# Layer 1's key bias added to the scores instead of multiplied into the weights, with four small jobs moved between engines

## The chip, the cores and the metric

The kernel runs on one core of a Trainium2 chip. The metric is the device time of one execution in microseconds (us). The five engines run side by side, each in its own program order, and hand work over with semaphores: TensorE (PE in the rows; PEld is its weight load), VectorE (DVE), ScalarE (ACT), GpSimd (POOL), and SyncE (SP), which issues most DMAs. Matmul results land in PSUM; GpSimd works on SBUF only.

## The reference

Four residual layers over x of shape 8 x 256 x 256 (8 batches, 256 tokens, 256 features, 16 heads of 16), all in float32:

```python
x = x + cross_attention(x, f, seq_len)          # layer 0: masked keys and one "self" key for each query
x = x + sparse_or_dense_attention(x, u_prev)    # layer 1, below
x = x + x @ W[cat] + b[cat]                     # layer 2: one of 64 matrices for each batch
x = x + layer_norm(x + relu(x @ W1[lang] + b1[lang]) @ W2[lang] + b2[lang]) * gamma[lang] + beta[lang]   # layer 3

lam = 10 * exp(-5 * u_prev)                     # layer 1, one number for each batch
dense  = softmax(q @ k.T + lam * where(prior, 0, -1)) @ v
sparse = softmax over 32 listed keys of each query (with repeats, some masked) @ v
out = where(lam >= 1, sparse, dense) @ Wo + bo
```

A key that is listed c times in the sparse case has c times the weight exp(score), and a key that is not listed has none. So both cases are one softmax over all keys whose weights are multiplied by a factor (c, or exp(lam * (prior - 1))), or, the same thing, whose scores have the logarithm of the factor added before the exponential.

## The kernel before, in words

**Turns.** Batches go through a pipeline of ten turns, each of a phase X and a phase Y. In the X of turn i the 16 heads of batch i get their layer 0 row maxima, while batch i-2 gets its layer 1 exponentials and weighted sums; in between stand batch i-1's layer 0 output and layer 1 q and k. In Y, batch i-1 gets its layer 1 row maxima and batch i its layer 0 exponentials, while batch i-2 goes through layer 1's output, layers 2 and 3, and batch i+1 through layer 0's projections. Turns 2 to 6 are a hardware loop. Turn 8 has no layer 0 maxima in its X, turn 9 only the last batch's layer 1 sums and what follows them.

**Order.** Each phase has 26 numbered steps. Tables say in which step each engine does a head or a job: MAX_STEPS and EXP_STEPS for heads, SUM_STEPS for the four sums of four heads each (TensorE), COPY_STEPS for ScalarE's two copies of those sums, FILLS for what TensorE puts into the two work banks of PSUM, TAKES for who reads them out, SPLITS and STEP_OF for the rest. No scheduler stands behind: an engine does what its steps say, in that order, and waits.

**Scores.** q and k are split into three bfloat16 parts each (hi, mid, lo) and stacked, so that two bfloat16 matmuls of 128x256 give one head's scores. The split is a chain: ScalarE rounds hi (L733), another engine subtracts (rest, L358), ScalarE rounds mid (L737), the other engine subtracts again (lo, L364), and SyncE copies the parts into the stacks by DMA. For layer 0 the other engine is GpSimd, for layer 1 VectorE.

**Maxima.** TensorE scores a head into one of three banks (L544); VectorE reads it: one reduction in X (L942), in Y two custom instructions with a key bias (L949). After head 15 six small VectorE operations split the maxima (split_max, L962 to L972), TensorE transposes them (L665), ScalarE copies (L773) and issues a DMA into the q stack; the other attention's exponentials at the start of the next phase wait for this DMA.

**Exponentials.** TensorE scores a head into one of two banks (L556). In X, ahead of it, a 128x512 matmul (L554) adds -1e30 for keys not listed in the sparse case. ScalarE takes the exponential from PSUM into `weights` (L792). In X, VectorE (6 heads, L980) or GpSimd (10 heads, L1203) multiplies `weights` by `key_w` in place; turns 8 and 9 leave all 16 heads to VectorE. Then TensorE sums (L576), and ScalarE copies (L797).

**Other names.** l0_v, l0_self_v, l1_v and the like are projections of one batch, 8 matmuls each (L494, L502). `x_bo` and `x1_bo` are x and x1 with the output biases added (GpSimd, L1225, L1248). `x_b` and `x_beta` are layer 3's x with b2 and with beta added (GpSimd, L1252, L1253). `dense_w` is the dense factor's exponential (ScalarE, L831).

Of the kernel before, what the change touches and what calls it, by code (L numbers as in the profile page):

```python
# [66 lines left out]
FILLS = {"X": {"l0_out": 0, "l1_q": 1, "l1_k": 4, "priorT": 11, "countT": 14, "l0_v": 14, "l0_maxT": 18,  # L67
# [5 lines left out]

TAKES = {"X": {"l0_out": 0, "l1_q": 2, "l1_k": 4, "priorT": 11, "countT": 14, "l0_v": 16, "l0_maxT": 18,
# [8 lines left out]
EXP_STEPS = {"X": (0, 0, 1, 1, 2, 3, 3, 5, 5, 6, 7, 7, 7, 8, 9, 9),  # L83
             "Y": (0, 0, 2, 2, 3, 3, 4, 4, 5, 5, 6, 6, 7, 7, 9, 9)}

SUM_STEPS = {"X": (5, 13, 16, 17), "Y": (3, 5, 8, 11)}
COPY_STEPS = {"X": (13, 21), "Y": (6, 13)}

SPLIT_MAX = {"X": 16, "Y": 20}
SPLITS = {"X": (5, 7, 8, 11), "Y": (6, 6, 9, 12)}  # L90

STEP_OF = {"dense_w": 6, "key_w": 9, "x_bo": 14, "max_bias": 18, "self_wv": 22, "self_w": 23,
               "layer_norm": 24, "ln_end": 25}
WEIGH_LAG = 3

DVE_HEADS = (0, 1, 2, 3, 7, 11)

LAST_DVE_HEADS = tuple(range(H))


def dve_heads(turn):
    return LAST_DVE_HEADS if turn >= B else DVE_HEADS


def weighed_before(turn, by_dve):

    return sum(len(dve_heads(u)) if by_dve else H - len(dve_heads(u)) for u in range(2, turn))
# [1204 lines left out]
```

## Time and profile before

| | us |
|---|---|
| median of 3 runs | 635.87 |
| lowest, highest | 631.03, 639.63 |
| the profiled execution's own time | 634.76 |
| its span in the trace | 633.0 |
| TensorE, VectorE, ScalarE, GpSimd busy | 494.5, 462.1, 265.7, 214.6 |
| mean granted TensorE clock | 0.918 of 2.4 GHz |

The profile is of one execution. Busy times of an engine are summed over stages with different limits, so a stage is read by its own rows: a row of the timeline gives the start, the time from the first start to the last end of merged instructions, the engine, the line, the operation, output and inputs, how many were merged, and in brackets the idle time ahead of it and who ended it. Instructions of one engine overlap a little at their ends, so what a stream of them takes is read from start to start. The end of a matmul is modelled: two that follow each other 0.22 us apart can show 0.38 us each.

### The profile page before, as it was taken

The numbers are of one execution on the slowest core, as the hardware profiler recorded it, in microseconds if no ns is written. First come the engines' busy times: TensorE is split into PE (matmuls) and PEld (weight loads), VectorE is DVE, ScalarE is ACT, GpSimd is POOL, SyncE is SP. The second block draws the span as 40 slices with busy tenths as digits, with TensorE's granted clock in tenths as the row PEclk, the third lists the DMA queues.
The fourth block names the chain that finished last, engine by engine and source line by source line (L and its number), as shares of the span: only waits on it lengthen the run. The fifth ranks groups of instructions, "written<-read, shape, count | busy, mean of one in ns | idle before, by whom it ended". The sixth has DMA issues, their size and how long they took to land. (4 is left out here: it accounts for less than half of the span.)

```text
span 633.0 us, 11013 instructions
## 1 busy us (share of the span) xinstructions
PE 494.5 (78%) x3320; PEld 324.1 (51%) x3342; DVE 462.1 (73%) x1166; ACT 265.7 (42%) x490; POOL 214.6 (34%) x168
## 2 busy tenths in 40 slices
PE   4548686878798878997898779987988787848674
PEld 4415364555466545673566456654665445515242
DVE  5999277668669883989398947895698759459733
ACT  1204513815481447335553646264724462531430
POOL 9701200116623471428132833265223702000102
PEclk9858778988999999989999999899999989888787
DMA  5310313042303240314130522033022300230100
GB/s 173 100 35 2 92 42 103 2 125 61 104 10 94 84 115 2 100 36 138 28 100 18 122 62 76 26 100 101 25 76 67 102 2 3 67 100 1 50 20 17
DMA packets 48720, 40.80 MB, mean 64 GB/s; under 512 B 9395, under 2 KB 48692, under 8 KB 48692
## 3 DMA queue, kind: packets, MB, share of 16 engines
q1 hardware_dynamic: 47876, 40.06, 22.8%
q10 hardware_dynamic: 816, 0.39, 0.2%
q8 instruction: 14, 0.23, 0.2%
q14 instruction: 14, 0.11, 0.1%
HBM read 12.72 MB, written 2.10 MB: 23 GB/s over the span
## 5 line engine op out<-in xcount | busy, mean ns | idle before, releaser
L792 ACT ACTIVATE weights<-ps_exp 128x512 f32<-128x512 f32 x256 | 143.1, 600 | 103.7 <-PE ps_exp L556 98.5
L949 DVE CUSTOM_DVE_ANT_0 ps_max<-ps_max,max_bias 128x256 f32<-128x256 f32 x256 | 100.6, 457 | 84.7 <-PE ps_max L544 84.6
L1203 POOL TENSOR_TENSOR weights<-weights,key_w 128x512 f32<-128x512 f32 x60 | 102.2, 1734 | 75.2 <-ACT weights L792 75.2
L556 PE MATMUL ps_exp<-q_stack,k_stack 100*128 100x256 bf16 x512 | 98.7, 284 | 28.1 <-DMA q_stack<-maxT 19.9
L544 PE MATMUL ps_max<-k_stack,q_stack 97*128 97x256 bf16 x512 | 99.7, 291 | 25.2 <-DVE rowmax L942 11.7
L576 PE MATMUL ps_sum<-weights,vals 128*32 128x256 f32 x1024 | 70.0, 392 | 30.0 <-DVE weights L980 20.8
L942 DVE TENSOR_REDUCE rowmax<-ps_max 128x2 f32<-128x512 f32 x128 | 82.4, 683 | 14.0 <-PE ps_max L544 14.0
L544 PEld LDWEIGHTS ps_max<-k_stack,q_stack 97*128 97x128 bf16 x512 | 46.1, 101 | 60.4 <-DVE rowmax L942 23.9
L556 PEld LDWEIGHTS ps_exp<-q_stack,k_stack 100*128 100x128 bf16 x512 | 47.3, 101 | 54.8 <-issue 17.1
L980 DVE TENSOR_TENSOR weights<-weights,key_w 128x512 f32<-128x512 f32 x68 | 66.6, 1012 | 4.8 <-ACT weights L792 4.8
L576 PEld LDWEIGHTS ps_sum<-weights,vals 128*32 128x32 f32 x1024 | 28.1, 110 | 58.6 <-issue 22.9
L554 PE MATMUL ps_exp<-unlistedT,gate_exp 128*128 128x512 bf16 x106 | 44.2, 417 | 3.0 <-ACT weights L792 2.0
L358 POOL TENSOR_TENSOR rest<-qk,parts 128x1024 f32<-128x1024 f32 x8 | 17.1, 2132 | 85.2 <-ACT parts L733 85.2
L757 ACT ACTIVATE qk<-ps_work,b_heads 128x256 f32<-128x256 f32 x64 | 26.8, 471 | 35.6 <-PE ps_work L494 35.6
L502 PE MATMUL ps_work<-w,fT 128*128 128x256 f32 x128 | 36.7, 436 | 3.3 <-DVE x L1050 2.0
L494 PE MATMUL ps_work<-attnT,w 128*128 128x256 f32 x128 | 35.2, 424 | 3.1 <-DVE self_qk L1034 2.1
L949 DVE DVE_READ_ACCUMULATOR2_ANT rowmax<- 128x1 f32 x256 | 36.4, 142 | 0.0
L749 ACT ACTIVATE attnT<-ps_work 128x512 f32<-128x512 f32 x16 | 9.6, 598 | 62.7 <-PE ps_work L480 62.7
L1234 POOL TENSOR_TENSOR self_wv<-self_v,self_w 128x128 f32<-128x128 f32 x32 | 12.8, 432 | 62.9 <-ACT self_v L767 62.9
L1248 POOL TENSOR_TENSOR x_bo<-x1T,b_o 128x512 f32<-128x512 f32 x8 | 8.3, 1041 | 72.0 <-DVE x2T L1050 72.0
L1252 POOL TENSOR_TENSOR x_b<-x,ba 128x512 f32<-128x512 f32 x8 | 10.1, 1266 | 66.6 <-ACT x L749 66.6
L911 DVE SCALAR_TENSOR_TENSOR sums<-iota_k,idx_f,sums 128x256 f32<-128x256 f32 x62 | 30.3, 530 | 1.0
(138 smaller groups left out, 784.5 us busy)
## 6 DMA issues: line engine op xcount, KB each, us to landing
q_stack<-parts SPq DMA_DIRECT2D x96, 128.0 KB, 2.4
k_stack<-parts SPq DMA_DIRECT2D x96, 128.0 KB, 2.4
f_in<-in_fside_BxSxS SPq DMA_DIRECT2D x8, 256.0 KB, 4.1
...
```

The source lines that it names most:

```text
L494: last = mm(dst[:, blk * S:(blk + 1) * S], w[:, c, blk * P:(blk + 1) * P], srcT[:, c, :], start=(c == 0), stop=(c == ND - 1))
L502: last = mm(dst[:, k * D:(k + 1) * D], srcT[:, c, k * P:(k + 1) * P], w[:, c, :], start=(c == 0), stop=(c == ND - 1))
L544: last = mm(dst[:, k * S:(k + 1) * S], q_stack[layer][0:ROWS_MAX, at, k * P:(k + 1) * P], k_stack[layer][0:ROWS_MAX, at, :], start=True, s ...
L554: mm(dst, gate_exp[:], unlistedT[:].rearrange("p t s -> p (t s)"), start=True, stop=False)
L556: last = mm(dst[:, k * S:(k + 1) * S], k_stack[layer][0:ROWS_EXP, at, k * P:(k + 1) * P], q_stack[layer][0:ROWS_EXP, at, :], start=not lay ...
L576: last = mm(ps_sum[j * STRIP:(j + 1) * STRIP, (g % 2) * S:(g % 2 + 1) * S], vals[layer][:, k, e, :], weights[:, e % RING, k * S:(k + 1) * ...
L792: op(weights[:, e % RING, :], ps_exp[:, e % 2, :], ACT.Exp).then_inc(exp_done, 1)
L911: last = v.scalar_tensor_tensor(into[:, k, :], iota_k[:], idx_f[:, k, j:j + 1], so_far[:, k, :], ALU.is_equal, ALU.add)
L942: v.tensor_reduce(rowmax[0][:, :, slot(e):slot(e) + 1], ps_max[:, e % MAX_BANKS, :].rearrange("p (t s) -> p t s", t=NT), AX.X, ALU.max).th ...
L949: last = v.tensor_tensor_reduce(scores, scores, max_bias[:, k, :], 1.0, MAX_START, ALU.add, ALU.max, rowmax[1][:, k, slot(e):slot(e) + 1])
L980: v.tensor_tensor(wt, wt, key_w[:], ALU.mult).then_inc(weighted_dve, 1)
L1203: g.tensor_tensor(wt, wt, key_w[:], ALU.mult).then_inc(weighted_pool, 1)
```

## The change

Layer 1's factor becomes a bias. `key_bias` is made once a turn by two VectorE operations in Y (from the logarithm of the counts, made once by ScalarE, and from the prior); VectorE adds it to each head's scores on the way from PSUM to `weights`, and ScalarE takes the exponential from `weights`, in place. The 128x512 matmul (L554), both kinds of weighing and `dense_w` go. So in X the two score banks are freed by VectorE, no longer by ScalarE. Four moves go with it: the two output biases from GpSimd to ScalarE (two 128x256 activations in place of one 128x512 addition), b2 into the adapter's matmul as a 65th row of W2 against a row of ones (so `x_b` goes), layer 1's rest and lo from VectorE to GpSimd, at the start of its X, and all tables of steps are new.

```diff
-MAX_STEPS = {"X": (0, 1, 1, 1, 3, 4, 5, 5, 6, 7, 8, 8, 8, 10, 13, 13),
-             "Y": (3, 3, 4, 6, 6, 7, 7, 9, 10, 10, 12, 14, 15, 16, 18, 19)}
+MAX_STEPS = {"X": (0, 1, 1, 1, 3, 3, 4, 5, 6, 6, 7, 8, 8, 9, 12, 12),
+             "Y": (2, 3, 4, 5, 6, 6, 7, 9, 10, 11, 12, 14, 15, 16, 19, 20)}
-SUM_STEPS = {"X": (5, 13, 16, 17), "Y": (3, 5, 8, 11)}
-COPY_STEPS = {"X": (13, 21), "Y": (6, 13)}
+SUM_STEPS = {"X": (5, 12, 15, 18), "Y": (3, 5, 8, 11)}
+COPY_STEPS = {"X": (18, 19), "Y": (5, 12)}
...
             def score_keys(t, ph, layer, e):
-                wait(pe, exp_done, n)
+                if layer and e >= 2:
+                    wait(pe, biased, t.count(lambda i: biased_before(i) + e - 1))
...
-                if layer:
-                    mm(dst, gate_exp[:], unlistedT[:].rearrange("p t s -> p (t s)"), start=True, stop=False)
...
+                if layer:
+                    wait(act, biased, t.count(lambda i: biased_before(i) + e + 1))
+                    op(wt, wt, ACT.Exp).then_inc(exp_done, 1)
...
+                    if ph == "X" and t.runs("setup") and s == STEP_OF["logs"]:
+                        act.wait_ge(clipped, 1)
+                        op(list_bias[:], list_bias[:], ACT.Ln).then_inc(logs_ready, 1)
...
+            def add_bias(t, e):
+                before = lambda i: scored_before(EXP_PARTS, i, "X")
+                wait(dve, exp_scored, t.count(lambda i: before(i) + e + 1))
+                wait(dve, summed, t.count(lambda i: (before(i) + e - RING) // PER_GROUP + 1))
+                if e == 0:
+                    wait(dve, key_bias_ready, t.count(lambda i: i - 1))
+                v.tensor_tensor(weights[:, e % RING, :], ps_exp[:, e % 2, :], key_bias[:], ALU.add).then_inc(biased, 1)
...
+            def add_output_bias(to, src, layer, ready):
+                for c in range(ND):
+                    last = op(to[:, c, :], src[:, c, :], ACT.Identity, bias=b_o[:, layer, c:c + 1])
+                last.then_inc(ready, 1)
...
             def phase_x(t):
+                if t.runs("l0_rest"):
+                    split_rest(pool, g, t, 1, 1)
+                    split_lo(pool, g, t, 1, 1)
...
-                    g.tensor_tensor(x3_b[:], x3[:], over_tokens(ba2[:]), ALU.add).then_inc(x3_b_ready, 1)
```

VectorE in the last third of a steady X, before (L942 the row maxima, L980 a weighing, L358's partner L364 the lo part, L962 and on split_max):

```order
L942 TENSOR_REDUCE rowmax<-ps_max 128x2
L980 TENSOR_TENSOR weights<-weights,key_w 128x512
L364 TENSOR_TENSOR parts<-rest,parts 128x1024
L942 TENSOR_REDUCE rowmax<-ps_max 128x2 x2
L962 TENSOR_TENSOR max<-rowmax,self_score 128x32
```

and now (L945 the row maxima, L1117 the bias added, L965 split_max):

```order
L1117 TENSOR_TENSOR weights<-ps_exp,key_bias 128x512
L945 TENSOR_REDUCE rowmax<-ps_max 128x2
L1117 TENSOR_TENSOR weights<-ps_exp,key_bias 128x512
L945 TENSOR_REDUCE rowmax<-ps_max 128x2
L945 TENSOR_REDUCE rowmax<-ps_max 128x2 x2
L965 TENSOR_TENSOR max<-rowmax,self_score 128x32
```

Additions and maxima now take turns, nothing of the split of q and k stands between them, and three maxima end the stream.

TensorE from the last head's maximum scores of a steady X to the transpose of the maxima, before (L576 a sum of four heads, L502 l0_v, L665 the transpose):

```order
L544 MATMUL ps_max<-k_stack,q_stack 128x256 x2
L576 MATMUL ps_sum<-weights,vals 32x256 x8
L502 MATMUL ps_work<-w,xT 128x256 x4
L576 MATMUL ps_sum<-weights,vals 32x256 x8
L576 MATMUL ps_sum<-weights,vals 32x256 x8
L665 MATMUL ps_work<-ident_b,max_parts 128x128 x2
```

and now (L530 the scores, L558 the sums, L488 l0_v, L647 the transpose; behind it the projection l0_self_v):

```order
L530 MATMUL ps_max<-k_stack,q_stack 128x256 x2
L558 MATMUL ps_sum<-weights,vals 32x256 x8
L488 MATMUL ps_work<-w,xT 128x256 x4
L558 MATMUL ps_sum<-weights,vals 32x256 x8
L647 MATMUL ps_work<-ident_b,max_parts 128x128 x2
L558 MATMUL ps_sum<-weights,vals 32x256 x8
L488 MATMUL ps_work<-w,fT 128x256 x4
```

The last sum moved behind the transpose, and by COPY_STEPS ScalarE's first copy of the sums, for which the third sum waits, now comes after its copy of l0_v.

## Rows read from the trace of the kernel before

**Rows 1.** Page, part 1: busy us, share of the span, instructions.

```profile
PE 494.5 (78%) x3320; PEld 324.1 (51%) x3342; DVE 462.1 (73%) x1166; ACT 265.7 (42%) x490; POOL 214.6 (34%) x168
```

**Rows 2.** By stretch: length, busy PE, PEld, DVE, ACT, POOL, granted clock, DMA share, GB/s.

```profile
275.00:307.10 32.10, 24.81 (x184) 15.92 (x185) 26.39 (x37) 15.15 (x29) 19.46 (x15) 1.00 0.34 99
307.10:341.20 34.10, 30.98 (x229) 21.52 (x229) 25.69 (x97) 17.74 (x33) 8.82 (x7) 1.00 0.17 47
540.00:568.00 28.00, 19.37 (x137) 11.49 (x137) 13.36 (x21) 13.54 (x25) 0.00 (x0) 0.87 0.33 92
```

**Rows 3.** Timeline of VectorE, X of turn 4.

```profile
277.17 0.68 DVE L942 TENSOR_REDUCE rowmax<-ps_max 128x2 f32<-128x512 f32 x1
277.77 0.67 DVE L1050 TENSOR_TENSOR x1T<-ps_work,x_bo 128x512 f32<-128x512 f32 x1
278.36 1.87 DVE L942 TENSOR_REDUCE rowmax<-ps_max 128x2 f32<-128x512 f32 x3
...
284.79 2.83 DVE L980 TENSOR_TENSOR weights<-weights,key_w 128x512 f32<-128x512 f32 x2
...
290.55 2.20 DVE L358 TENSOR_TENSOR rest<-qk,parts 128x1024 f32<-128x1024 f32 x1
...
300.87 0.85 DVE L962 TENSOR_TENSOR max<-rowmax,self_score 128x32 f32<-128x32 f32 x1
...
302.52 0.19 DVE L972 TENSOR_TENSOR max_parts<-max_rest,max_parts 128x32 bf16<-128x32 f32 x1
```

**Rows 4.** Timeline of GpSimd, the same X.

```profile
290.39 10.29 POOL L1203 TENSOR_TENSOR weights<-weights,key_w 128x512 f32<-128x512 f32 x6 [1.64 <-ACT weights L792]
300.64 1.04 POOL L1225 TENSOR_TENSOR x_bo<-xT,b_o 128x512 f32<-128x512 f32 x1
```

**Rows 5.** Timeline of TensorE, end of that X and start of Y.

```profile
296.89 1.99 PE L502 MATMUL ps_work<-w,xT 128*128 128x256 f32 x8
298.81 1.07 PE L576 MATMUL ps_sum<-weights,vals 128*32 128x256 f32 x16
...
302.77 0.28 PE L665 MATMUL ps_work<-ident_b,max_parts 128*128 128x128 bf16 x2 [0.96 <-DVE max_parts L972]
...
306.56 0.61 PE L556 MATMUL ps_exp<-q_stack,k_stack 100*128 100x256 bf16 x4 [1.72 <-DMA q_stack<-maxT]
```

**Rows 6.** Timeline of VectorE, Y of turn 4 and the next X's first maximum.

```profile
311.08 0.43 DVE L949 CUSTOM_DVE_ANT_0 ps_max<-ps_max,max_bias 128x256 f32<-128x256 f32 x1 [7.80 <-PE ps_max L544]
...
333.97 0.88 DVE L966 CAST max_parts<-rowmax 128x32 bf16<-128x32 f32 x1
334.89 1.20 DVE L968 TENSOR_TENSOR max_rest<-rowmax,max_parts 128x32 f32<-128x32 f32 x1
...
342.76 0.68 DVE L942 TENSOR_REDUCE rowmax<-ps_max 128x2 f32<-128x512 f32 x1
```

**Rows 7.** Timeline of GpSimd, the same Y.

```profile
333.55 1.27 POOL L1252 TENSOR_TENSOR x_b<-x,ba 128x512 f32<-128x512 f32 x1 [4.70 <-ACT x L749]
```

**Rows 8.** Groups by line and shape: busy us, mean ns, idle before, releasers.

```profile
L554 PE MATMUL ps_exp<-unlistedT,gate_exp 128*128 128x512 bf16 x106 | 44.2, 417 | 3.0 <-ACT weights L792 2.0
L757 ACT ACTIVATE qk<-ps_work,b_heads 128x256 f32<-128x256 f32 x64 | 26.8, 471 | 35.6 <-PE ps_work L494 35.6
L364 POOL TENSOR_TENSOR parts<-rest,parts 128x1024 bf16<-128x1024 f32 x8 | 17.6, 2194 | 11.7 <-ACT parts L737 11.7
L749 ACT ACT_TABLE_LOAD x1 | 1.3, 1283 | 4.9 <-PE ps_work L480 4.9
```

**Rows 9.** Timeline of GpSimd, then VectorE, near the end.

```profile
626.24 1.26 POOL L1253 TENSOR_TENSOR x_beta<-x,bet 128x512 f32<-128x512 f32 x1
...
626.37 0.69 DVE L1050 TENSOR_TENSOR x<-ps_work,x_b 128x512 f32<-128x512 f32 x1 [3.85 <-PE ps_work L635]
```

**Rows 10.** Timeline of ScalarE in the last X.

```profile
594.66 0.60 ACT L792 ACTIVATE weights<-ps_exp 128x512 f32<-128x512 f32 x1 [0.28 <-PE ps_exp L556]
...
603.56 1.09 ACT L792 ACTIVATE weights<-ps_exp 128x512 f32<-128x512 f32 x2 [0.21 <-PE ps_exp L556]
```

More of the change, by code:

```diff
@@ L66, with biased_before @@
 STEPS = 26
[L67 removed]
+FILLS = {"X": {"l0_out": 0, "l1_q": 1, "l1_k": 3, "priorT": 10, "countT": 13, "l0_v": 12, "l0_maxT": 17,
                "l0_self_v": 25},
[4 rows of a table removed]
[L74 removed]
[5 rows of a table removed]
[L81 to L107 removed]
[3 rows of a table added]
+TAKES = {"X": {"l0_out": 0, "l1_q": 1, "l1_k": 4, "priorT": 11, "countT": 15, "l0_v": 12, "l0_maxT": 18,
[4 rows of a table added]
+MAX_STEPS = {"X": (0, 1, 1, 1, 3, 3, 4, 5, 6, 6, 7, 8, 8, 9, 12, 12),
+             "Y": (2, 3, 4, 5, 6, 6, 7, 9, 10, 11, 12, 14, 15, 16, 19, 20)}
+EXP_STEPS = {"X": (0, 0, 1, 1, 2, 3, 4, 4, 5, 5, 6, 6, 6, 7, 8, 8),
+             "Y": (0, 0, 1, 2, 3, 3, 4, 4, 5, 5, 6, 6, 7, 7, 9, 9)}
+SUM_STEPS = {"X": (5, 12, 15, 18), "Y": (3, 5, 8, 11)}
+COPY_STEPS = {"X": (18, 19), "Y": (5, 12)}
+SPLIT_MAX = {"X": 12, "Y": 20}
+SPLITS = {"X": (5, 8, 10, 14), "Y": (6, 9, 11, 12)}
+STEP_OF = {"x1_bo": 17, "logs": 16, "key_bias": 9, "x_bo": 11, "max_bias": 16, "self_wv": 20, "self_w": 21,
+           "layer_norm": 22, "ln_end": 25}
+def biased_before(turn):
+    return H * sum(runs("l1_exp", u) for u in range(turn))
 def at_step(table, s):
@@ L563, in sum_values @@
                 last_head = PER_GROUP * (g + 1)
-                if layer:
-                    mine = sum(e in t.dve_heads() for e in range(last_head))
-                    wait(pe, weighted_dve, t.count(lambda i: weighed_before(i, True) + mine))
-                    wait(pe, weighted_pool, t.count(lambda i: weighed_before(i, False) + last_head - mine))
-                else:
-                    wait(pe, exp_done, t.count(lambda i: before(i) + last_head))
+                wait(pe, exp_done, t.count(lambda i: before(i) + last_head))
                 wait(pe, sums_copied, t.count(lambda i: before(i) // H * 2 + g // 2))
@@ L816, in phase @@
                             split_mid(t, layer, back)
+                    if ph == "X" and t.runs("l0_self") and s == STEP_OF["x_bo"]:
+                        if t.fixed and t.i == 0:
+                            act.wait_ge(setup_taken, len(SETUP_FILLS))
+                        wait_copied(act, t, "l0_out")
+                        wait(act, part_hi[0], t.count(lambda i: i + 1))
+                        add_output_bias(x_bo, xT, 0, x_bo_ready)
+                    if ph == "Y" and t.runs("l1_v") and s == STEP_OF["x1_bo"]:
+                        wait_copied(act, t, "l1_out")
+                        wait_copied(act, t, "l0_out")
+                        add_output_bias(x1_bo, x1T, 1, x1_bo_ready)
                     if ph == "X" and t.runs("l0_max") and s == STEP_OF["self_w"]:
@@ L1041, in take @@
                     to, add, ready, back = {"l0_out": (x1T, x_bo, x_bo_ready, 1), "l1_out": (x2T, x1_bo, x1_bo_ready, 2),
-                                            "l3_adapt": (x4, x3_b, x3_b_ready, 2)}[name]
+                                            "l3_adapt": (x4, x3, None, 2)}[name]
                     wait_filled(dve, t, name)
-                    wait(dve, ready, t.count(lambda i: i - back + 1))
+                    if name == "l3_adapt":
+                        wait_copied(dve, t, "l3_x")
+                    else:
+                        wait(dve, ready, t.count(lambda i: i - back + 1))
                     if name == "l0_out":
@@ L1243, in phase_y @@
                 n = t.count(lambda i: max(i - 1, 0)) if t.runs("l1_rest") else 0
-                if t.runs("l1_v"):
-                    wait_copied(pool, t, "l1_out")
-                    wait_copied(pool, t, "l0_out")
-                    g.tensor_tensor(x1_bo[:], x1T[:], by_feature(b_o[:, 1, :]), ALU.add).then_inc(x1_bo_ready, 1)
                 if t.runs("l1_rest"):
```

153 lines of the change are left out of this document (60 added, 93 removed), and 14 rows, old and new, of tables (FILLS, TAKES).

## The prediction

> **What bounds the kernel now.** I read the page's busy times first [rows 1]: TensorE 78%, VectorE 73%, so neither alone. Then the busy times by stretch [rows 2], where each turn falls into two phases. In X (275.0 to 307.1) VectorE is busy 26.4 of 32.1 us and TensorE 24.8; in Y (307.1 to 341.2) it is TensorE 31.0 and VectorE 25.7 of 34.1. The chain of waits breaks off after the last 10 us, so the links come from the timelines.
>
> VectorE's timeline of X [rows 3] shows a stream almost without a gap from the first row maximum at 277.17 to the end of split_max at 302.71 (302.52 + 0.19): 25.5 us. TensorE's timeline [rows 5] shows what hangs on it: the maxima are transposed at 302.77, as soon as they are split, copied and moved by DMA, and Y's first exponentials start at 306.56, when the DMA lands. So VectorE's stream sets the length of X. VectorE then idles 7.8 us until TensorE gives it Y's first maximum at 311.08 [rows 6]. In Y TensorE is the tighter engine, and at its end the same chain of split, transpose and DMA leads to the next X, whose first maximum starts at 342.76.
>
> Two things make VectorE slow here, and the reader should see both. Its operations with both inputs in SBUF wait for GpSimd: two weighings take 2.83 us and one rest 2.20 [rows 3] while GpSimd weighs six heads in 10.29 us [rows 4]; the first split operation lasts 0.85, until GpSimd's x_bo (300.64 + 1.04) is done, while its last takes 0.19. In Y the first two take 0.88 and 1.20 [rows 6] behind x_b [rows 7] and x_beta. Operations with one input in PSUM don't wait: a 128x512 addition takes 0.69 us inside a GpSimd addition [rows 9], as without one (0.67 [rows 3]).
>
> **The sum is made against the profiled execution's own 634.8 us** (span 633.0 and 1.8 around it), 1.1 below the median of the runs shown, 635.87.
>
> **Steady X (turns 2 to 7).** Removed from VectorE: six weighings at about 1.2 us and rest and lo at about 2.2. Added: 16 additions of a bias, PSUM and SBUF to SBUF, 128x512. That is the form of x1T's addition, which is followed 0.59 us later by the next operation, as row maxima follow each other by 0.60 ((1.87 - 0.67) / 2) [rows 3]. The bounds are 0.60 and a contended weighing's 1.2; I take 0.60 since the form is the same and [rows 9] show it untouched by GpSimd. The stream is then 16 maxima, 16 additions and x1T, 33 x 0.60 = 19.8 us, and split_max, 1.84 now, less the 0.66 that it waits for x_bo: 1.2. VectorE is done 21.0 us after its first maximum instead of 25.5.
>
> TensorE keeps up: a head needs two matmuls of scores and two of exponentials, 0.22 us a pair, and the removed 128x512 matmul [rows 8] had 0.22 as well.
>
> But not all of the 4.5 arrives. Head 15's maximum can be scored when head 12's is read, four operations before the end: 19.8 - 2.4 = 17.4. Behind that score now stand, in TensorE's order, a sum (1.0), l0_v (1.9), then a wait for ScalarE's copy of l0_v and its copy of the sums (0.2 + 0.6 + 0.6), a sum (1.0, with its wait 1.2), and only then the transpose; the sum and l0_v are priced by [rows 5]. That is 17.6 + 1.0 + 1.9 + 1.4 + 1.2 = 23.1. GpSimd's lo, 2.19 us [rows 8], can also hold split_max: the last exponential ends at 18.7, mid at 19.8, lo at 22.0, and split_max, if it loses all of that, at 23.2. So the transpose comes at 23.3 in place of 25.6 (302.77 - 277.17). A steady X gains 2.3; I take 2.2, with ends 0.5 and 4.4.
>
> ScalarE gains x_bo, two activations of 0.47 [rows 8], and takes its exponentials from SBUF; at 15.2 busy of 32.1 [rows 2] it has room. SyncE's stacks follow the last exponential's score, which stays where it was, and lo at 22.0 still precedes its DMAs.
>
> **Steady Y.** TensorE's work there is unchanged. Y's first maximum moves ahead of l0_q and starts 2 us earlier, but TensorE is full, and by my count along its order head 9 is scored at the same time. At the end x_b is gone, so split_max takes 1.2 in place of 2.6 (333.97 to about 336.5): 1.3 earlier. Against that l1_v (2 us of TensorE) now stands between head 15's scores and the transpose, and l3_x and l3_hidden ahead of them. I take 0.6 a Y, ends -0.5 and 2.5, seven times. VectorE's two factor operations are replaced by two like ones; ScalarE's x1_bo takes the place of its `dense_w`.
>
> **The last phases.** X of turn 8 and 9 have no maxima, and all weighing was VectorE's. Early in turn 9 a head took 0.88 us (0.60 and 0.28 idle), later two took 1.30 (1.09 and 0.21) [rows 10]; now VectorE's 0.60 each. Turn 9: six heads by 0.28, ten by 0.05, and 0.3 for the last wait for x_b: 2.5. Turn 8, mostly held by projections: 1.4. Y of turn 8: 0.9 by x_b.
>
> **Setup.** One logarithm in turn 1 brings two table loads, 1.28 us each [rows 8], and 0.6 of work. The first load and the logarithm stand between head 15 and ScalarE's copy of the maxima: 2.0 lost; the second load is hidden by the DMA behind that copy. The Trainium skill (ScalarE: Activation LUTs, What ACT_TABLE_LOAD costs) prices a switch of tables at about 2.66 us with its drain; by it the loss would be 3.4 and the sum 1.4 higher. No switch between two tables is in this trace.
>
> **The sum:** 6 x 2.2 = 13.2, 7 x 0.6 = 4.2, 1.4 + 0.9 + 2.5 = 4.8, less 2.0: 20.2 saved, 614.6 in place of 634.8. At the median that is 616.
>
> **Rivals.**
>
> 1. TensorE's order gives it back. Both phases now end with TensorE work ahead of the transpose. If the sums or l1_v come 2 us later than I count, X gains 0.5 and Y nothing: 634.8 - 3.0 - 4.8 + 2.0 = 629. For it: TensorE is nearly full in Y. Against: X has 7 us of slack.
>
> 2. Both phases gain whole: X 3.3 (TensorE's tail half hidden), Y 1.5 by the earlier maximum and the free split: 634.8 - 19.8 - 10.5 - 4.8 + 2.0 = 602.
>
> 3. TensorE's clock. In the stretch with TensorE busy 19.4 of 28.0 us (0.69) the granted clock was 0.87, between 2.4 and 1.2 GHz; in X and Y of turn 4 (0.77, 0.91) it was 1.00 [rows 2]. X without the gate has 24.8 - 16 x 0.22 = 21.3 busy in 29.8 us: 0.71, close to the first. A clock of 0.87 is 26% of X, 7.7 us, at the lower level, 3.9 us of matmuls lost; if all of it reached the end, 6 x 3.9 = 23 would turn 615 into 638. The Trainium skill (TensorE: Matmul & The Clock Gate, Part 1: The HAM clock gate) makes the low level the default, which activity lifts; by that rule, removing matmuls that only add a mask has a price. Against: turn 8's low clock follows gaps of 4 us, which a steady X doesn't have, and X's slack takes most of it.
>
> 4. Slower: the additions contend. If GpSimd's rest and lo, or `key_bias` in SBUF, make them cost like weighings, 1.2, a steady X is 16 x 0.6 - 2.2 = 7.4 longer: 634.8 + 44.4 - 4.2 - 4.8 + 2.0 = 672. It decides from 0.74 us an addition on (2.2 / 16 more than 0.60), and makes the kernel over 2% slower from about 0.95. Against: [rows 9], and GpSimd has 4.4 us of such work in X where it had 17.
>
> 5. The change does less than it says, since VectorE's stream wasn't the bound: then X and Y stay, 632. The transposes that follow split_max within 0.1 us speak against it; I count it with rival 1.
>
> **How the numbers follow.** The forecast has 0.46, rival 1 (with 5) 0.20, rival 2 0.11, rival 3 0.13, rival 4 and other ways of getting slower 0.10. Predicted is the forecast's 616. Its own range is 608 to 624, by X gains of 1 to 3.5. The range 602 to 636 takes in rivals 1 and 2 and most of rival 3 and leaves out rival 4 and the rest of 3. A difference of 2%, here 623.2, is about what a measurement of this kernel can tell from no change. Faster: nearly all of the forecast and rival 2, 0.56. Slower: rival 4, 0.10. Within 2%: 0.34.
>
> **What would show it.** Right: additions 0.60 apart in VectorE's timeline, about 20 us from X's first maximum to the start of split_max, the transpose some 2 us behind, split operations in Y of 0.2 each, granted clock as before. Wrong: idle time of VectorE in X ended by scores of exponentials; additions of 0.8 or more; a transpose that starts later than 25 us after X's first maximum, with idle time ended by ScalarE's copies; low clock in the loop's turns; or shorter X whose time comes back as longer Y.

## The result and the profile after

The changed kernel took 605.94 us (median of 4 runs, 603.81 to 608.15) and the kernel before, beside it, 636.29 (631.03 to 639.63): a ratio of 0.953, 95% interval 0.946 to 0.961. The profiled execution's own time is 603.8 us with a span of 602.0, where the kernel before had 634.8 and 633.0. So 31 us went in the traces and 30.4 between the medians, where the forecast's sum was 20.2. The 605.94 lies below the forecast's own range of 608 to 624 and inside the predicted 602 to 636.

The page of the changed kernel, busy times (answers [rows 1]) and three groups (line, engine, operation, count, then busy us and mean ns, then idle time before):

```profile
PE 479.7 (80%) x3214; PEld 312.5 (52%) x3214; DVE 436.6 (73%) x1204; ACT 279.9 (47%) x517; POOL 119.8 (20%) x100
...
L778 ACT ACTIVATE weights<-weights 128x512 f32<-128x512 f32 x128 | 78.3, 628 | 85.0 <-DVE weights L1117 84.9
L1117 DVE TENSOR_TENSOR weights<-ps_exp,key_bias 128x512 f32<-128x512 f32 x128 | 83.5, 680 | 7.0 <-PE ps_exp L544 6.4
L945 DVE TENSOR_REDUCE rowmax<-ps_max 128x2 f32<-128x512 f32 x128 | 83.5, 681 | 1.6 <-PE ps_max L530 1.5
```

GpSimd lost 95 us of work and VectorE 25.5 of busy time. TensorE has 106 recorded instructions fewer (the 128x512 products of [rows 8]; the program made 16 in each of 8 turns, 128, and some matmul records are missing from the trace) but only 15 us less: 44.2 us of products went, overlapped with their neighbours, and what is left takes longer. ScalarE's exponential reads SBUF now and takes 628 ns.

Each phase ends with the transposes of the maxima (end of [rows 5]). Measured from one to the next, in us of the two spans:

| stretch | before | after | saved | forecast |
|---|---|---|---|---|
| start to the transposes of turn 1's X | 105.2 | 99.3 | 5.8 | -2.0 |
| X of turns 2 to 7, sum | 197.5 | 185.6 | 11.9 | 13.2 |
| Y of turns 1 to 7, sum | 232.4 | 222.7 | 9.7 | 4.2 |
| turn 8 | 53.2 | 49.4 | 3.8 | 2.3 |
| turn 9 | 44.7 | 45.0 | -0.3 | 2.5 |

Each column comes from the trace of one execution. Two kernels with the same loop (this one and the one without the logarithm, below) differ by some 2 us in single Xs and by 1.4 in their sum, so the sums are the safer reading.

VectorE's timeline of X in turn 4 (start, duration, engine, line, operation, tiles), which answers [rows 3], and GpSimd's last operation there:

```profile
260.50 0.68 DVE L945 TENSOR_REDUCE rowmax<-ps_max 128x2 f32<-128x512 f32 x1
...
263.49 0.68 DVE L1117 TENSOR_TENSOR weights<-ps_exp,key_bias 128x512 f32<-128x512 f32 x1
264.09 0.68 DVE L945 TENSOR_REDUCE rowmax<-ps_max 128x2 f32<-128x512 f32 x1
264.69 0.68 DVE L1117 TENSOR_TENSOR weights<-ps_exp,key_bias 128x512 f32<-128x512 f32 x1
...
278.54 1.88 DVE L945 TENSOR_REDUCE rowmax<-ps_max 128x2 f32<-128x512 f32 x3
280.54 1.94 DVE L965 TENSOR_TENSOR max<-rowmax,self_score 128x32 f32<-128x32 f32 x1
...
283.27 0.19 DVE L975 TENSOR_TENSOR max_parts<-max_rest,max_parts 128x32 bf16<-128x32 f32 x1
```

```profile
280.31 2.12 POOL L350 TENSOR_TENSOR parts<-rest,parts 128x1024 bf16<-128x1024 f32 x1 [4.49 <-ACT parts L717]
```

Additions and maxima alternate every 0.60 us, and the last maximum ends at 280.42, 19.9 us after the first began: the forecast had 19.8. Then the split's first operation stands 1.94 us beside GpSimd's lo. The split ends at 283.46; the transposes start only at 286.31. TensorE's timeline, which answers [rows 5], and the busy times by stretch (length, PE, PEld, DVE, ACT, POOL, granted clock, DMA share, GB/s) say why:

```profile
278.62 1.94 PE L558 MATMUL ps_sum<-weights,vals 128*32 128x256 f32 x16
280.49 3.64 PE L488 MATMUL ps_work<-w,xT 128*128 128x256 f32 x8
285.30 1.07 PE L558 MATMUL ps_sum<-weights,vals 128*32 128x256 f32 x16 [1.18 <-ACT sums L789]
286.31 0.28 PE L647 MATMUL ps_work<-ident_b,max_parts 128*128 128x128 bf16 x2
```

```profile
260.50:277.00 16.50, 12.50 (x88) 7.77 (x87) 16.48 (x29) 10.71 (x19) 2.13 (x1) 1.00 0.33 88
277.00:284.00 7.00, 6.31 (x28) 3.25 (x26) 6.69 (x13) 3.00 (x5) 2.12 (x1) 0.51 0.63 171
...
560.00:587.60 27.60, 22.46 (x115) 9.82 (x116) 11.87 (x21) 11.62 (x19) 0.00 (x0) 0.51 0.12 34
```

The granted clock is 0.51 from 277.0 to 284.0, near the end of X, the 1.2 GHz level: the sum takes 1.94 where it takes 1.07, l0_v 3.64 where [rows 5] has 1.99. Every X of turns 2 to 7 has such a stretch at its end (l0_v 2.4 to 3.8), and 27.6 us of turn 9 have one too.

The end of Y in turn 4: VectorE, GpSimd and TensorE (answers [rows 6, 7]).

```profile
317.42 0.18 DVE L969 CAST max_parts<-rowmax 128x32 bf16<-128x32 f32 x1
317.64 0.19 DVE L971 TENSOR_TENSOR max_rest<-rowmax,max_parts 128x32 f32<-128x32 f32 x1
...
318.26 0.69 DVE L1047 TENSOR_TENSOR x<-ps_work,x 128x512 f32<-128x512 f32 x1
```

```profile
315.12 1.26 POOL L1225 TENSOR_TENSOR x_beta<-x,bet 128x512 f32<-128x512 f32 x1 [6.91 <-ACT x L730]
```

```profile
319.01 0.28 PE L647 MATMUL ps_work<-ident_b,max_parts 128*128 128x128 bf16 x2 [0.23 <-DVE x L1047]
```

GpSimd is done at 316.38, a microsecond before the split begins, and the split's first operations take 0.18 and 0.19 instead of 0.88 and 1.20. The whole split, four operations, takes 0.85 us instead of 2.56. But the transposes no longer follow it at once: by the new order they wait for VectorE's addition of the adapter's output (L1047), which comes behind the split, and start 0.74 us after the split's end where they started 0.15 after it.

### The profile page after: what moved, and what is told of

It is laid out like the page before. It is cut to its first block and busy times, and to the rows that moved or that the text cites. A ratio compares the mean times of both kernels' runs of the same rounds, so it can differ in the third digit from the quotient of the medians.

```text
span 602.0 us, 10716 instructions
## 1 busy us (share of the span) xinstructions
PE 479.7 (80%) x3214; PEld 312.5 (52%) x3214; DVE 436.6 (73%) x1204; ACT 279.9 (47%) x517; POOL 119.8 (20%) x100
## 5 line engine op out<-in xcount | busy, mean ns | idle before, releaser
L530 PE MATMUL ps_max<-k_stack,q_stack 97*128 97x256 bf16 x512 | 100.9, 292 | 23.3 <-DVE rowmax L945 12.1
L778 ACT ACTIVATE weights<-weights 128x512 f32<-128x512 f32 x128 | 78.3, 628 | 85.0 <-DVE weights L1117 84.9
L1117 DVE TENSOR_TENSOR weights<-ps_exp,key_bias 128x512 f32<-128x512 f32 x128 | 83.5, 680 | 7.0 <-PE ps_exp L544 6.4
L558 PE MATMUL ps_sum<-weights,vals 128*32 128x256 f32 x1024 | 79.3, 435 | 11.0 <-ACT sums L789 9.5
L945 DVE TENSOR_REDUCE rowmax<-ps_max 128x2 f32<-128x512 f32 x128 | 83.5, 681 | 1.6 <-PE ps_max L530 1.5
L784 ACT ACTIVATE weights<-ps_exp 128x512 f32<-128x512 f32 x128 | 69.7, 601 | 19.7 <-PE ps_exp L544 19.5
L344 POOL TENSOR_TENSOR rest<-qk,parts 128x1024 f32<-128x1024 f32 x16 | 34.1, 2133 | 218.7 <-ACT parts L713 218.7
L530 PEld LDWEIGHTS ps_max<-k_stack,q_stack 97*128 97x128 bf16 x512 | 46.1, 101 | 60.5 <-DVE rowmax L945 23.2
L558 PEld LDWEIGHTS ps_sum<-weights,vals 128*32 128x32 f32 x1024 | 30.0, 119 | 43.6 <-issue 21.9
L350 POOL TENSOR_TENSOR parts<-rest,parts 128x1024 bf16<-128x1024 f32 x16 | 34.3, 2145 | 40.4 <-ACT parts L717 40.4
L743 ACT ACTIVATE vals<-ps_work 128x512 f32<-128x512 f32 x16 | 9.6, 597 | 56.1 <-PE ps_work L488 56.1
L488 PE MATMUL ps_work<-w,fT 128*128 128x256 f32 x128 | 33.6, 407 | 2.4 <-ACT vals L743 0.8
L1225 POOL TENSOR_TENSOR x_beta<-x,bet 128x512 f32<-128x512 f32 x8 | 10.1, 1264 | 111.1 <-ACT x L730 111.1
L480 PE MATMUL ps_work<-x1T,w 128*128 128x256 f32 x128 | 31.2, 386 | 0.3 <-DVE x1T L1047 0.2
L488 PEld LDWEIGHTS ps_work<-w,fT 128*128 128x128 f32 x128 | 24.1, 198 | 9.5 <-issue 2.8
```

Source lines behind the costliest of these rows:

```text
L344: ops.tensor_tensor(rest[layer][:], qk[layer][:], parts[layer][:, 0, :, :], ALU.subtract).then_inc(part_rest[layer], 1)
L350: ops.tensor_tensor(parts[layer][:, 2, :, :], rest[layer][:], parts[layer][:, 1, :, :], ALU.subtract).then_inc(part_lo[layer], 1)
L480: last = mm(dst[:, blk * S:(blk + 1) * S], w[:, c, blk * P:(blk + 1) * P], srcT[:, c, :], start=(c == 0), stop=(c == ND - 1))
L488: last = mm(dst[:, k * D:(k + 1) * D], srcT[:, c, k * P:(k + 1) * P], w[:, c, :], start=(c == 0), stop=(c == ND - 1))
L530: last = mm(dst[:, k * S:(k + 1) * S], q_stack[layer][0:ROWS_MAX, at, k * P:(k + 1) * P], k_stack[layer][0:ROWS_MAX, at, :], start=True, s ...
L558: last = mm(ps_sum[j * STRIP:(j + 1) * STRIP, (g % 2) * S:(g % 2 + 1) * S], vals[layer][:, k, e, :], weights[:, e % RING, k * S:(k + 1) * ...
```

## Experiments

Theories: the forecast's (VectorE's stream and TensorE's tail set X, split_max without x_b sets Y) against TensorE's clock (rival 3), contention of the additions (rival 4), and "only the order matters". Three gains are to be explained: those of X, of Y and of turn 1.

### Dead products in place of the removed ones

```
 def score_rows(t, ph, layer, e):
+    if ph == "X" and t.runs("l1_exp"):
+        mm(dst, ident_b[:], still[:], start=True, stop=True)
...
 def score_keys(t, ph, layer, e):
+    if layer and not t.runs("l0_max"):
+        mm(dst, ident_b[:], still[:], start=True, stop=True)
```

> The changed kernel with TensorE's removed work put back as dead work: ahead of each first-layer-0 score of phase X in turns 2 to 7 (16 a phase) and ahead of each of layer 1's exponential scores in turns 8 and 9 one bf16 product of 128x512 is made and overwritten by the score; nothing reads it. In the changed kernel's trace the granted clock falls to 0.5 at the end of X in turns 2 to 7 (l0_v takes 2.4 to 3.8 us in place of 1.99) and for 27 us of turn 9. Theory A (the low clock comes from TensorE having less to do since the log-bias products went): with the dead products the low stretches at X's end and in turn 9 go, l0_v takes about 2.0 us, and each X from its first row maximum to the transposes of the maxima takes about 23.5 us in place of 25.2; 6 x 1.7 and up to 2.5 in turn 9 give 593 to 600 us, that is more work and less time. Theory B (the clock falls all the same): l0_v stays at 2.4 to 3.8 us, and the time is 604 to 612. Theory C (the dead products are in the way of the scores): the clock stays up, but VectorE waits for scores in each X, 16 x 0.22 us a phase and 32 x 0.22 us in turns 8 and 9; 610 to 630 us.

Measured: 594.32 us, ratio 0.937 (0.932 to 0.942). More work, less time than the changed kernel's 605.94. X of turn 4, TensorE and the stretches:

```profile
277.43 1.99 PE L489 MATMUL ps_work<-w,xT 128*128 128x256 f32 x8
280.59 1.07 PE L563 MATMUL ps_sum<-weights,vals 128*32 128x256 f32 x16 [1.17 <-ACT sums L794]
281.60 0.28 PE L652 MATMUL ps_work<-ident_b,max_parts 128*128 128x128 bf16 x2
```

```profile
258.50:275.00 16.50, 13.90 (x96) 9.11 (x99) 16.05 (x27) 10.77 (x19) 2.14 (x1) 1.00 0.29 88
275.00:281.60 6.60, 4.90 (x47) 2.57 (x45) 6.32 (x13) 4.09 (x7) 2.12 (x1) 1.00 0.65 177
```

The low stretch at X's end is gone, l0_v is 1.99 in each of turns 2 to 7, and X from transposes to transposes is 29.7 us (28.6 in turn 2); the six sum to 177.2, 8.4 less than in the changed kernel. Turn 9 takes 40.3 in place of 45.0. Turn 8 takes 53.9 in place of 49.4: there the dead products stand in front of layer 1's projections. 8.4 + 4.7 - 4.5 is 8.6 of the 9.1 us between the spans. Theory A holds for X and turn 9, theory C for turn 8. From X's first maximum (257.76) to the transposes it is now 23.8 us; the forecast said 23.3. The products aren't free here: VectorE's stream from the first maximum to the last takes 20.5 us instead of 19.9, as it waits a little for scores. This run's interval and the changed kernel's (0.946 to 0.961) don't overlap.

### Dead products in turn 9 only, and the long waits filled

```
-    if layer and not t.runs("l0_max"):
+    if layer and not t.runs("l1_max"):
```

> As the first of these kernels (dead 128x512 products ahead of the scores of X in turns 2 to 7), but in the tail only turn 9 has them, ahead of its 16 exponential scores; turn 8 has none. In the first one the stretch from the transposes of turn 7's Y to those of turn 8's took 53.9 us against 49.4 in the changed kernel, and from there to the end 40.3 against 45.0. Theory A (in turn 8 the dead products only delay layer 1's projections, in turn 9 they keep the clock up): 49.4 and 40.3, and 6 X phases of 29.7; 588 to 592 us. Theory B (turn 9's clock followed from what turn 8 did): turn 9 goes back to 45; 592 to 597 us.

Measured: 594.60 us, ratio 0.936 (0.931 to 0.941). Turn 9 stays at 40.1, so it didn't depend on turn 8: theory A for turn 9. Turn 8 takes 50.9, not 49.4, so 3.0 of the 4.5 us come back. The rest may be the low clock at its beginning (its first projection takes 3.62 us here and with the products, 2.87 in the changed kernel); no run separates that. The time is no lower than with the products in turn 8 too (594.32).

The same, and additionally:

```
+    if ph == "X" and not t.runs("l0_max"):    # turns 8, 9, ahead of the wait for the maxima
+        for _ in range(14): mm(ps_exp[:, 0, :], ident_b[:], still[:], start=True, stop=True)
+    if ph == "Y" and not t.runs("l0_max"):    # turn 8, ahead of the wait for layer 1's keys
+        for _ in range(24): mm(ps_max[:, 0, :], ident_b[:], still[:], start=True, stop=True)
```

> As the kernel beside it (dead products in X of turns 2 to 7 and ahead of turn 9's scores, none ahead of turn 8's), and the three long waits of TensorE in the tail filled with dead 128x512 products too: 14 ahead of the first exponential score of turns 8 and 9, where TensorE waited 3.4 to 3.8 us for the maxima to come back by DMA, and 24 ahead of the first row-maximum score of turn 8's Y, where it waited 2.7 to 5.4 us for layer 1's keys; behind these waits the granted clock was 0.5 to 0.7 in the traces so far. Theory A (the clock falls because TensorE has stood still): no low stretch is left in turns 8 and 9, turn 8 gets shorter by 3 to 5 us, turn 9 by 0 to 2; 582 to 588 us. Theory B (turn 8 hangs on the way from ScalarE through the splits and the DMAs to the scores, TensorE's clock is beside the path): within 2 us of the kernel beside it. Theory C (the fillers are longer than the waits): 2 to 6 us slower than the kernel beside it.

Measured: 592.68 us, ratio 0.931 (0.927 to 0.935); turn 8 50.5, turn 9 39.3. TensorE at the start of turn 8's Y, first without and then with the fillers:

```profile
530.23 1.45 PE L533 MATMUL ps_max<-k_stack,q_stack 97*128 97x256 bf16 x6 [3.44 <-DMA k_stack<-parts]
```

```profile
525.15 5.13 PE L669 MATMUL ps_max<-still,ident_b 128*128 128x512 bf16 x23 [0.16 <-issue]
530.11 0.82 PE L533 MATMUL ps_max<-k_stack,q_stack 97*128 97x256 bf16 x6
```

The last DMA of layer 1's keys in the run with the fillers:

```profile
526.29 0.60 SPq L391 DMA_DIRECT2D k_stack<-parts  x1
```

The six score matmuls take 0.82 instead of 1.45, so the clock is up, but turn 8 gains 0.4 us, turn 9 0.9. The size is theory B's, but the run doesn't show that turn 8 hangs on something else than TensorE's speed. The DMA above landed 2.4 us later, at 528.7, so the fillers ran on for 1.4 us after the keys were there (theory C). Counted from the turn's start the keys landed after 27.8 us with the fillers and 30.2 without: the way to them did get 2.4 us shorter with the clock. From the scores to the turn's end it then took 21.3 us at a granted clock of 0.92, without the fillers 20.7 at 0.84, so that part got no shorter with the clock. What shorter fillers would give was not run. The intervals of the two kernels overlap.

### A shorter tail of X for TensorE

```
-l0_v: fill 12, take 12;  SUM_STEPS X (5, 12, 15, 18);  COPY_STEPS X (18, 19)
+l0_v: fill 9,  take 9;   SUM_STEPS X (5, 12, 18, 18);  COPY_STEPS X (12, 19)
```

> The changed kernel with TensorE's tail of phase X made shorter: the values of layer 0 (l0_v) made at step 9 in place of 12, the third and fourth quarter of the sums both behind the transposes, and the copies of the sums at steps 12 and 19. In X of turn 4 of the changed kernel the split of the maxima ended at 283.46 and the transposes began at 286.31, behind l0_v 3.64 us, a wait of 1.18 for ScalarE's copy of the sums, and sums of 1.07. Theory A (TensorE's tail sets the end of X): the transposes follow the split at 0.2 us, 2 to 2.8 us earlier in each of 6 or 7 phases; 587 to 594 us. Theory B (VectorE's stream of additions and maxima sets the end, and the moved l0_v delays the scores that feed it): the stream gets longer by as much; 603 to 610 us.

Measured: 614.11 us, ratio 0.971 (0.965 to 0.978): neither theory, slower. TensorE, end of X in turn 4:

```profile
289.18 0.29 PE L647 MATMUL ps_work<-ident_b,max_parts 128*128 128x128 bf16 x2 [3.42 <-DVE max_parts L975]
289.39 3.10 PE L558 MATMUL ps_sum<-weights,vals 128*32 128x256 f32 x32
292.42 2.47 PE L488 MATMUL ps_work<-w,fT 128*128 128x256 f32 x8
294.73 0.60 PE L544 MATMUL ps_exp<-q_stack,k_stack 100*128 100x256 bf16 x4
```

The transposes do follow the split at once, and X shrinks to 30.0 us in turns 4 to 7 (31.3 in the changed kernel). But the sums that were moved behind the transposes hold up Y's first exponentials: they start 5.6 us behind the transposes where the changed kernel had 3.6 (286.31 to 289.92), and each steady Y grows from 32.7 to 34.8. The tail was only moved over the phase's border, and the low clock with it: the granted clock is 0.50 from 290.0 to 293.4, the two sums take 3.10 us where one takes 1.07 at the high level, and l0_self_v behind them 2.47 where it takes 1.99. So some 1.0 us of the delay is the moved sum and some 1.3 the low clock, less the 0.4 that the changed kernel waited for the DMA there.

### The order of before with the changed operations

All tables from `FILLS` to `STEP_OF` are those of the kernel before; of them:

```
-SUM_STEPS X (5, 12, 15, 18);  COPY_STEPS X (18, 19);  SPLIT_MAX X 12;  l0_v: fill 12, take 12
+SUM_STEPS X (5, 13, 16, 17);  COPY_STEPS X (13, 21);  SPLIT_MAX X 16;  l0_v: fill 14, take 16
```

> The changed kernel's operations in the order of the kernel before: the tables of steps (fills, takes, maxima, exponentials, sums, copies, splits, and the steps of the single operations) are those before the change. Theory A (the gain comes from the operations that VectorE no longer makes, the order matters little): 606 to 614 us. Theory B (the gain needs the new order, above all the split of the maxima at step 12 in place of 16 and l0_v at 12 in place of 14): at least half of the gain goes; 618 to 632 us.

Measured: 606.93 us, ratio 0.955 (0.952 to 0.958): theory A in the total, but not in the parts. Turn 1's Y ends at 136.3, as before the change (135.7), while the changed kernel is there at 128.8. X of turn 1 ends at 102.8 (105.2 before, 99.3 in the changed kernel). X of turns 2 to 7 sums to 179.6, 6.0 less than in the changed kernel; Y of turn 7 takes 31.3 instead of 29.7 and turn 9 46.9 instead of 45.0. So the new order gave 7.5 us in turns 0 and 1 and took 6 back in X of turns 2 to 7, where its l0_v takes 3.1 us on average against 2.5 here. What else the order takes there I have not separated. X of these turns is thus shorter than before by the operations, not by their order.

### Layer 1's splits back on VectorE

```
+    if ph == "X" and t.runs("l0_rest"):
+        if s == SPLITS[ph][1]: split_rest(dve, v, t, 1, 1)
+        if s == SPLITS[ph][3]: split_lo(dve, v, t, 1, 1)
...
-    if t.runs("l0_rest"):
-        split_rest(pool, g, t, 1, 1); split_lo(pool, g, t, 1, 1)
```

> The changed kernel with one part undone: the two 128x1024 subtractions that split layer 1's queries and keys (rest and lo) are back on VectorE, at steps 8 and 14 of phase X, 2.20 and 2.29 us in the trace before. Theory A (in turns 2 to 7 TensorE's tail sets X's end, with nearly 3 us between the end of the split of the maxima and the transposes; VectorE's stream sets it in turn 1): turn 1 is longer by 4.4 us, each of turns 2 to 7 by 1.0 to 2.0 us (4.5 us of stream, less the 1.1 us that the split now waits for GpSimd and about 2 of slack); 614 to 622 us. Theory B (VectorE's stream sets the end throughout): 4.4 us in each of 7 turns less 1.1 in each; 627 to 635 us. Theory C (VectorE was not the bound in any turn): 605 to 609 us.

Measured: 607.93 us, ratio 0.957 (0.955 to 0.960); theory C in size, for another reason. VectorE in X of turn 4:

```profile
283.48 1.22 DVE L344 TENSOR_TENSOR rest<-qk,parts 128x1024 f32<-128x1024 f32 x1
...
286.61 0.19 DVE L965 TENSOR_TENSOR max<-rowmax,self_score 128x32 f32<-128x32 f32 x1
...
287.71 1.22 DVE L350 TENSOR_TENSOR parts<-rest,parts 128x1024 bf16<-128x1024 f32 x1
```

The 2.20 us of [rows 3] were the price beside a weighing GpSimd. With GpSimd still, the same subtraction takes 1.22, lo falls behind the split of the maxima, and the split's first operation takes 0.19 instead of 1.94. X of turns 3 to 7 sums to 155.8 against 156.5. It is 3.1 us behind by the end of turn 1, 2.7 of it in that turn's Y. X of turn 2 is 2.7 longer too, but in the kernel without the logarithm, whose loop is the changed kernel's, this X is 2.1 longer as well (31.2 against 29.1), so most of that may be the spread between executions.

### GpSimd busy beside the additions

```
+    wait(pool, biased, t.count(lambda i: biased_before(i) + 1))
+    for k in range(10): g.tensor_tensor(spare[:], still[:], still[:], ALU.add)   # one after the other
```

> The changed kernel with ten dead additions of 128x512 on GpSimd in each X of turns 2 to 9, SBUF to SBUF, begun when VectorE has made its first log-bias addition. It asks whether VectorE's additions, with one operand in PSUM and one in SBUF, are slowed by GpSimd at work; the fourth rival of the forecast (672 us) rested on it, and the trace of the changed kernel can't tell, as GpSimd stands still there for all but two operations of X. Theory A (an operation with its input in PSUM is not slowed): the additions and the row maxima stay 0.60 us apart beside the busy GpSimd, 0.68 us each; time within 3 us of the changed kernel. Theory B (they are slowed as the weighing from SBUF was, 1.16 to 1.4 us each beside GpSimd): 1.2 apart for the stretch that GpSimd is busy, some 10 additions longer by 0.6 in each X, 6 us a phase; 640 us or more.

Measured: 603.49 us (one run, so without an interval). GpSimd and VectorE:

```profile
261.64 11.09 POOL L1205 TENSOR_TENSOR spare<-still 128x512 f32<-128x512 f32 x10 [5.08 <-DVE weights L1118]
```

```profile
265.57 0.68 DVE L1118 TENSOR_TENSOR weights<-ps_exp,key_bias 128x512 f32<-128x512 f32 x1
266.17 0.68 DVE L946 TENSOR_REDUCE rowmax<-ps_max 128x2 f32<-128x512 f32 x1
266.77 0.68 DVE L1118 TENSOR_TENSOR weights<-ps_exp,key_bias 128x512 f32<-128x512 f32 x1
```

Theory A. Eleven microseconds of GpSimd's work from SBUF to SBUF change nothing for additions with one input in PSUM. X of turns 3 to 7 sums to 156.5, as in the changed kernel. Rival 4 has no ground.

### GpSimd busy at the end of Y

```
+    g.tensor_tensor(spare[:], x3[:], over_tokens(bet[:]), ALU.add)
+    g.tensor_tensor(spare2[:], x3[:], over_tokens(bet[:]), ALU.add)
     g.tensor_tensor(x3_beta[:], x3[:], over_tokens(bet[:]), ALU.add)
```

> The changed kernel with two dead additions of 128x512 (1.26 us each) on GpSimd ahead of x_beta in phase Y, so that GpSimd is at work again while VectorE splits layer 1's maxima, as before the change (there x_b and x_beta ran from 333.55 to 336.03 in Y of turn 4, and the first two operations of the split took 0.88 and 1.20 us in place of 0.18 and 0.19). Theory A (the removed x_b is what made Y shorter: the transposes follow the split): each Y of turns 1 to 7 is 1.0 to 1.4 us longer, 33.7 to 34.1 us in place of 32.7 in the steady turns; 612 to 617 us. Theory B (the transposes wait for the adapter's addition or for l1_v, the split has slack): Y stays at 32.7 to 33.0; 604 to 608 us.

Measured: 611.81 us, ratio 0.963 (0.958 to 0.968). VectorE and TensorE, Y of turn 4:

```profile
317.70 1.20 DVE L972 TENSOR_TENSOR max_rest<-rowmax,max_parts 128x32 f32<-128x32 f32 x1
```

```profile
320.08 0.28 PE L648 MATMUL ps_work<-ident_b,max_parts 128*128 128x128 bf16 x2 [1.28 <-DVE x L1048]
```

Theory A: one operation of the split stretches to the 1.20 of [rows 6], Y of turns 2 to 6 is 33.7 to 34.0 us (turn 7's 30.8 in place of 29.7), about 1.0 more. That is most of the 1.2 that a steady Y gained. It is 1.1 of the 2.4 that Y of turn 7 gained, and says nothing of turn 1, whose Y has no x_b and gained 1.2; with the order of before, turn 7's Y takes 31.3 and turn 1's 33.4, so there the order had a part.

### Without the logarithm

```
-op(list_bias[:], list_bias[:], ACT.Ln)
+op(list_bias[:], list_bias[:], ACT.Identity)
```

> The changed kernel with the logarithm left out: ScalarE copies list_bias in place of taking its Ln in turn 1, so that no second table is loaded (the changed kernel has two ACT_TABLE_LOAD of 1.28 us around it). The forecast had put 2.0 us on the path of turn 1 for this. In the changed kernel's trace the first load stood at 97.99, before the Ln had its operand, and the copy of the maxima came at 100.37. Theory A (the loads stand on the path): turn 1's Y begins 2 us earlier; 603 to 605 us. Theory B (the first load runs while ScalarE waits for its operand and the second while it waits for the scores): 0 to 0.8 us; the same time as the changed kernel within 1 us.

Measured: 607.12 us, ratio 0.953 (0.946 to 0.959), the same as the changed kernel. ScalarE in turn 1, the changed kernel and then this one:

```profile
97.99 1.28 ACT L832 ACT_TABLE_LOAD   x1
99.83 0.63 ACT L832 ACTIVATE list_bias<-list_bias 128x512 f32<-128x512 f32 x1 [0.56 <-DVE list_bias L1058]
100.37 0.36 ACT L754 ACTIVATE maxT<-ps_work 48x256 bf16<-48x256 bf16 x1
```

```profile
98.90 0.63 ACT L832 ACTIVATE list_bias<-list_bias 128x512 f32<-128x512 f32 x1 [1.85 <-DVE list_bias L1058]
99.43 0.36 ACT L754 ACTIVATE maxT<-ps_work 48x256 bf16<-48x256 bf16 x1
```

The table is loaded before the operand is there: the load takes 1.28 of a wait that is 1.85 without it. The copy of the maxima comes 1.03 us behind the transposes with the loads and 1.02 without. Theory B.

### The two chains at the end of X

Both kernels start from the one with dead products in X and in turn 9.

```
-SPLITS = {"X": (5, 8, 10, 14), ...}
+SPLITS = {"X": (5, 8, 7, 14), ...}        # both
-TAKES X: "l0_v": 12
+TAKES X: "l0_v": 18                       # the second only: behind the copy of the sums
```

> The kernel with dead products in X of turns 2 to 7 and in turn 9, and ScalarE's conversion of the middle part of layer 1's split at step 7 of X in place of 10, so that GpSimd makes its last part some 2 us earlier and stands still while VectorE splits the maxima (there the split's first operation took 1.94 us beside GpSimd, 0.63 in turn 1 without). Theory A (TensorE's tail of sums and l0_v ends X within 0.4 us of the split, so an earlier split alone gives little): 0 to 0.4 us in each X; 591 to 596 us. Theory B (the split of the maxima alone sets the transposes): 1.3 us in each of 6 or 7 phases; 584 to 588 us.

> The kernel beside it (middle part at step 7, dead products), and on ScalarE the copy of layer 0's values put behind the copy of the sums, so that TensorE's third quarter of sums, and with it the transposes of the maxima, come 0.5 to 1.1 us earlier. Theory A (both chains end X within 0.4 us of each other and have to be shortened together): X from transposes to transposes 28.5 to 29.0 us in place of 29.7, 583 to 589 us. Theory B (something else, the stream of maxima and additions with its scores, sets the end): 591 to 596 us.

Measured: 595.13 us, ratio 0.938 (0.932 to 0.944), and 591.90, ratio 0.934 (0.927 to 0.940). The first kernel in X of turn 4, VectorE and TensorE:

```profile
279.79 0.19 DVE L971 TENSOR_TENSOR max<-rowmax,self_score 128x32 f32<-128x32 f32 x1
...
280.77 0.19 DVE L981 TENSOR_TENSOR max_parts<-max_rest,max_parts 128x32 bf16<-128x32 f32 x1
```

```profile
282.04 1.07 PE L563 MATMUL ps_sum<-weights,vals 128*32 128x256 f32 x16 [1.18 <-ACT sums L794]
283.05 0.29 PE L652 MATMUL ps_work<-ident_b,max_parts 128*128 128x128 bf16 x2
```

The split ends at 280.96, 2.1 us ahead of the transposes, and X is 29.7 as without the edit: TensorE's tail alone ends X, and in it the wait for ScalarE's copy of the sums: theory A. In the second kernel this wait is gone, and the transposes (281.64, X's first maximum at 259.06) come 22.6 us behind X's first maximum instead of 23.8; X of turns 3 to 7 is 28.4 to 28.5, as theory A had it. But steady Ys grow by 0.6 and turn 7's by 2.0, so 3 us remain, and the time is that of theory B. It has the lowest time but one can't tell it from the kernel with filled waits; the swap of the copies alone was not run. All kernels with dead products beat both the kernel before and the changed one.

## Why the forecast came out as it did

**The forecast had the direction, the shorter stream of VectorE, the tail of TensorE that then ends X, and the split without x_b in Y. It missed the clock, and its sum was 10.8 us short, through five terms that missed in both directions.** Of its signs of being right, the additions 0.60 apart, the 20 us to the split and the split's short operations in Y are there. Two of its signs of being wrong are there too: transposes later than 25 us after X's first maximum, behind a wait for ScalarE's copy, and a low clock in the loop's turns.

*Steady X: 2.2 forecast, 2.0 measured, but made differently, so that the two agree is luck.* VectorE's part is as worked out: 33 operations in 19.9 us. No run takes back the addition itself, so its share is read from the rows and from the order of before, with which X gets shorter too. The claim that TensorE's tail, not VectorE's stream, then ends X is what the early split showed. The transposes at 23.3 us are not: in the changed kernel they came at 25.8 in turn 4, on average 25.3 (26.5 before, 25.6 in [rows 3, 5]), since tail and low clock met: a gain of some 1.2. With the clock kept up it was 23.8. The other 0.7 us of a steady X came from its beginning, where the kernel before had a low stretch in turns 4 and 6 and the changed kernel has none (from the transposes to X's first maximum 7.7 and 7.8 us before, 5.9 after). The stretch in turn 4 of the kernel before, and l0_self_v in it, which takes 1.99 us in turn 5:

```profile
270.30:273.70 3.40, 3.40 (x9) 2.59 (x9) 1.73 (x7) 0.00 (x0) 0.81 (x1) 0.50 0.03 7
```

```profile
270.10 3.64 PE L502 MATMUL ps_work<-w,fT 128*128 128x256 f32 x8 [0.40 <-DVE x L1050]
```

*Rival 3, the clock, came true in part beside the forecast,* and I weighed it wrongly: the argument that X has no gaps of 4 us speaks of what preceded the low clock of turn 8 [rows 2], not of what must precede one, and X's slack is least where the clock fell, at the end. And the 1.00 of turn 4's X in [rows 2] begins at 275.00, behind the low stretch above: the trace before already had one in a steady X. Its price is the dead products' gain: 8.4 us in six Xs (the rival said 23) and 4.7 in turn 9. The Trainium skill (TensorE: Matmul & The Clock Gate, Part 1: The HAM clock gate) makes the low level the default which activity lifts; the runs agree, 605.9 us at a mean granted clock of 0.90 without the products and 594.3 at 0.95 with them (the clocks of the profiled executions).

*Steady Y: 0.6 forecast, 1.2 measured.* The mechanism, x_b off GpSimd, is confirmed by putting GpSimd's work back (1.0 us). The size was off in the split: I gave it the 1.2 of X's six operations, but Y's split has four and takes 0.85, so 1.7 us went and not 1.3. The 0.7 that I took off for l1_v was about right in size and wrong in cause: l1_v ended at 318.78, and the transposes waited 0.2 longer, for VectorE's addition of the adapter's output; this delay behind the split took 0.6 back (0.74 in place of 0.15).

*Setup: -2.0 forecast, +5.8 measured to the end of turn 1's X, and 1.1 in its Y.* Two errors. The logarithm costs the path nothing beyond its own 0.6 us, since the first load runs in a wait, and behind the second (101.55 to 102.83) the next activation starts at 102.85. The Trainium skill's price of a switch with its drain (ScalarE: Activation LUTs, What ACT_TABLE_LOAD costs), 2.66 us, appears nowhere on the path here. And I had no term for what the new order does in turns 0 and 1, although the split of the maxima there moves ahead of two operations on list and mask and rest and lo leave VectorE: with the order of before, all that turns 0 and 1 had gained up to the end of turn 1's Y is gone. Of the 5.8 up to the end of X, 3.5 go with the order (99.3 to 102.8); with rest and lo back on VectorE, X of turn 1 loses 0.4 and its Y 2.7.

*Turn 9: 2.5 forecast, -0.3 measured.* The 16 additions come faster, but 27.6 us stand at clock 0.51. The kernel before was not at the high level throughout turn 9 either: its mean granted clock there was 0.76, the changed kernel's 0.65. With dead products it is 0.93, and turn 9 gains 4.4 against before.

*Turn 8: 2.3 forecast, 3.8 measured.* Not taken apart by a run.

*Rival 1* (TensorE gives it back) holds for X's tail, not for Y. *Rival 2* is near for Y (10.5 in sum, 9.7 measured) and not for X (19.8, 11.9); its 602 lies nearer the result than the forecast's 616, but only because the gain of turns 0 and 1, which it hadn't either, makes up for the X that it had too large. *Rival 4* is refuted by the busy GpSimd, *rival 5* by X and Y, which got shorter.
